# The rest products of single blocks take high and low parts stacked in one operand

**Profiler page.** How to read it: one execution, slowest core, us unless ns; L and a number is a source line. 1 busy time by engine, 2 the same in 40 slices (tenths; PEclk the granted TensorE clock), 3 DMA queues, 4 the chain that set the end, 5 groups by cost and what they waited for, 6 DMA issues and landing times.

```text
span 2676.5 us, 56694 instructions
## 1 busy us (share of the span) xinstructions
PE 2609.0 (97%) x22528; PEld 2222.9 (83%) x22528; DVE 2018.8 (75%) x2976; ACT 1469.4 (55%) x2446; POOL 680.9 (25%) x583
## 2 busy tenths in 40 slices
PE   8999799997999799999999999999999999999999
PEld 8999799997999687888888788788788788778877
DVE  5555687686556688888788888888888878888886
ACT  4444332314666556666666665665656656566564
POOL 0000454640000232232232223223223223222321
PEclk9999899998999899999999999999999999999999
DMA  6554000002556665555555555556555555555552
GB/s 236 192 192 165 36 1 1 1 1 98 185 206 226 199 195 186 174 182 184 173 192 194 174 181 183 176 176 201 182 174 187 179 174 184 182 172 178 177 179 77
DMA packets 250485, 425.18 MB, mean 159 GB/s; under 512 B 17160, under 2 KB 247560, under 8 KB 250120
## 3 DMA queue, kind: packets, MB, share of 16 engines
q1 hardware_dynamic: 250248, 421.93, 47.3%
HBM read 319.09 MB, written 102.78 MB: 158 GB/s over the span
## 4 chain that ended last, share of the span: by engine, by line
PE 63%; DVE 2%; issue 1%; DMA 0%; ACT 0%; DVEq 0%; SPq 0%; ACTq 0%
PE d_bank L1095 50%; PE d_bank L1462 13%; DVE y L1336 1%; DVE y L1291 0%; DVE d_y_res L1306 0%; DMA y<-y_spill 0%; DVE d_v L1298 0%; ACT d_v L1240 0%; ACT y L1241 0%; ACT y L1257 0%; DVE tmp L180 0%; SPq L1134 0%; DVE d_w_hi L155 0%; DVE d_res L1319 0%; DVEq L1041 0%
## 5 line engine op out<-in xcount | busy, mean ns | idle before, releaser
L1095 PE MATMUL d_bank<-d_v,d_w_hi 128*128 128x448 f32 (+7 forms) x7392 | 1325.0, 373 | 19.9 <-DVE d_v L1298 16.3
L1095 PEld LDWEIGHTS d_bank<-d_v,d_w_hi 32*128 32x128 f32 (+2 forms) x7392 | 846.2, 186 | 189.3 <-issue 124.0
L1220 POOL CAST d_v<-d_v 64x896 fp32r<-64x896 f32 x448 | 503.0, 1123 | 1219.2 <-ACT y L1241 1189.1
L1095 PE MATMUL d_bank<-d_v,d_w_lo 32*128 32x416 f32 (+6 forms) x3696 | 802.7, 347 | 0.0
L1257 ACT ACTIVATE y<-d_bank,par 128x448 f32<-128x448 f32 (+1 forms) x1008 | 555.9, 589 | 428.6 <-PE d_bank L1095 422.2
L1336 DVE TENSOR_SCALAR y<-d_bank,par 128x448 f32<-128x448 f32 x896 | 579.5, 678 | 277.0 <-PE d_bank L1095 276.6
L1095 PEld LDWEIGHTS d_bank<-d_v,d_w_lo 32*128 32x128 f32 (+2 forms) x3696 | 433.8, 187 | 10.2
L1462 PE MATMUL d_bank<-y,d_w_out 128*32 128x224 f32 x7168 | 366.6, 355 | 4.2 <-DVE y L1336 1.0
L1462 PEld LDWEIGHTS d_bank<-y,d_w_out 128*32 128x32 f32 x7168 | 210.1, 109 | 154.9 <-ACT y L1257 69.7
L1291 DVE SCALAR_TENSOR_TENSOR y<-y,coef 128x448 f32<-128x448 f32 x336 | 291.0, 893 | 9.2 <-DMA y<-y_spill 9.1
L1246 ACT ACTIVATE d_x_res<-d_y_res,d_coef_sk 128x448 f32<-128x448 f32 x224 | 150.1, 671 | 249.9 <-DVE d_y_res L1306 249.9
(11 more groups left out here) (113 smaller groups left out, 2546.1 us busy)
## 6 DMA issues: line engine op xcount, KB each, us to landing
y<-x_dram SPq DMA_DIRECT2D x84, 672.0 KB, 5.2
y<-y_spill SPq DMA_DIRECT2D x84, 672.0 KB, 6.6
y_spill<-c_y SPq DMA_DIRECT2D x28, 1792.0 KB, 6.3
d_x_res<-xr_dram SPq DMA_DIRECT2D x112, 448.0 KB, 6.1
out_dram<-d_res SPq DMA_DIRECT2D x224, 224.0 KB, 2.1
a_x<-x_dram SPq DMA_DIRECT2D x26, 1792.0 KB, 7.0
d_y_res<-y_spill SPq DMA_DIRECT2D x112, 112.0 KB
y<-x_dram SPq DMA_DIRECT2D x28, 448.0 KB, 3.7
```

The source lines that it names most:

```text
L1095: return nc.tensor.matmul(place_in(to, rows, cols), w, source, **flags)
L1220: nc.gpsimd.tensor_copy(two_rows_of_tiles(ring[half], WT, 2, r), two_rows_of_tiles(ring[half], tile, 2, r)).then_inc(mix_done, 1)
```

**Old kernel.**

- time, median of 3: 2677.6 us (2676.16 to 2678.31)
- profiled execution: its own time: 2678.34 us
- profiled execution: span: 2676.5 us
- granted TensorE clock, mean: 0.989
- busy PE / PEld: 2609.0 (97%) / 2222.9 (83%) us
- busy DVE / ACT / POOL: 2018.8 (75%) / 1469.4 (55%) / 680.9 (25%) us
- chain that ended last: PE 63%, DVE 2%, issue 1%
- rest and main products on that chain (L1095): 50%
- second products on that chain (L1462): 13%
- last stage's first product: 922.3 us

**Computes.**

```python
out = relu(bn(conv1x1(x, w1)))            # 1024 -> 256 channels, 64 images of 14 x 14
out = relu(bn(conv3x3(out, w2)))          # 256 -> 256
out = bn(conv1x1(out, w3))                # 256 -> 1024
x = relu(x + softplus(residual_scale) * out)
# layer 1: 64 models, each on its own 16 channels
per_g = concat(x, the 8 neighbour shifts of x).reshape(b, 64, 9 * 16, h, w)
hdn = relu(einsum('bmchw,mdc->bmdhw', per_g, w1) + b1)       # 144 -> 128 a model
dx = einsum('bmdhw,mcd->bmchw', hdn, w2) + b2                # 128 -> 16
return x + dx
```

**Patch.** For the four groups of an octet that have one rest block (0, 3, 4, 7), a new operand `stack` holds in one 16-row half of a quarter the high part of the block, and in the other half its low part; the rest weights hold the block twice. Two products (high weights, low weights) take the place of three. To build `stack`, eight DMAs a step copy 16-row blocks within SBUF into `blocks` (four issued by ScalarE, four by SyncE), GpSimd copies them into `stack`, and VectorE turns the low halves into differences. The octets are reordered so that groups with one rest block come first, all rest products are 448 columns wide, `lo` of all three tiles comes before the first eviction, and ScalarE evicts position 7 as well.

```diff
-ORDER = (0, 2, 4, 6, 1, 3, 5, 7)
+ORDER = (0, 3, 4, 7, 1, 2, 5, 6)
+SETS = (ORDER[:4], ORDER[4:])
-ACT_EVICTS = 9
+ACT_EVICTS, DVE_EVICTS = 10, 7
...
-        def hid(o, j):
-            return banks[(j % 2 == o) * 4 + j // 2][:, 0:COLS]
+        def hid(j):
+            return banks[(j in SETS[1]) * 4 + j // 2][:, 0:COLS]
...
+        def blocks_at(u):
+            return h[:, HB - 2:HB, :] if u == 1 else blocks
+        def copy_blocks(engine, u, copies):
+            if u >= 2:
+                engine.wait_ge(stack_done, u)
+            for q, j in sorted(enumerate(SETS[0]), key=lambda of: (of[0] + 1) % 2):
+                t, block = (q + 1) % 2, (j + group_blocks(j)[1][0]) % OCT
+                engine.wait_ge(hi_done, 3 * u + t + 2)
+                src = slice(block * GC, block * GC + GC)
+                for copy in copies:
+                    to = block ^ copy
+                    engine.dma_start(blocks_at(u)[to * GC:to * GC + GC, :, :], x_win[src, u % 2, t:t + 2, :])\
+                        .then_inc(block_in[u % 2], 16)
...
@@ sync
             for step in range(STEPS):
+                if step + 2 < STEPS:
+                    copy_blocks(sync, step + 2, (1,))
                 if step >= 1:
                     store(step - 1, 0)
...
                 if step + 4 < STEPS:
+                    sync.wait_ge(block_in[step % 2], 128 * (step // 2 + 2))
                     load_window(step + 4)
@@ gpsimd
                 mix(v_lo, u, 4 * u + 2)
+                pool.wait_ge(mix_done, 4 * u + 4)
+                pool.wait_ge(block_in[u % 2], 128 * (u // 2 + 1))
+                nc.gpsimd.tensor_copy(two_rows_of_tiles(stack, 0, 2, place(u)[1]), as_rows_of_tiles(blocks_at(u)))\
+                    .then_inc(copy_done, 1)
@@ scalar
-                    for t in range(2):
+                    for t in range(WT):
                         relu_and_hi(step + 2, t)
+                    copy_blocks(act, step + 2, (0,))
                 evict(step, 0)
                 evict(step, 2)
-                if ahead:
-                    relu_and_hi(step + 2, 2)
                 evict(step, 4)
                 evict(step, 6)
+                evict(step, OCT - 1)
@@ vector
+            def stack_low(u):
+                dve.wait_ge(copy_done, u + 1)
+                for o in range(2):
+                    at = two_rows(stack, o, place(u)[1], NB)
+                    ins = nc.vector.scalar_tensor_tensor(at, at.bitcast(F32), pv("low"), as_rows(blocks_at(u)[:, o, :]),
+                                                         op0=ALU.mult, op1=ALU.add)
+                ins.then_inc(stack_done, 1)
...
                 if ahead:
-                    lo(step + 2, 0)
+                    for t in range(WT):
+                        lo(step + 2, t)
                 evict(step, 1)
-                if ahead:
-                    lo(step + 2, 1)
                 evict(step, 3)
...
-                if ahead:
-                    lo(step + 2, 2)
-                evict(step, 7)
                 for o in range(2):
                     residual_sum(step, o)
...
+                if ahead:
+                    stack_low(step + 2)
@@ tensor
-            def rest_products(step, o, odd):
+            def rest_products(step, o, two):
                 p, r, _ = place(step)
-                for n, (w, side) in enumerate(((w_hi, v_hi), (w_lo, v_hi), (w_hi, v_lo))):
-                    for q in range(4):
+                steps = ((w_hi, v_hi), (w_lo, v_hi), (w_hi, v_lo)) if two else ((w_hi, stack), (w_lo, stack))
+                for n, (w, side) in enumerate(steps):
+                    for q, j in enumerate(SETS[two]):
...
-                        ins = shifted_product(hid(o, j), w[p % 2][rows, WPP + 2 * o + odd, :], side[rows], tile, r,
-                                              shift, first, start=first, stop=o == 1 and n == 2)
+                        ins = nc.tensor.matmul(hid(j), w[p % 2][rows, WPP + 2 * o + two, :],
+                                               two_rows(side[rows], tile if two else o, r + dr, NB + NB * dc),
+                                               start=o == 0 and n == 0, stop=o == 1 and n == len(steps) - 1)
...
             def first_rests(step):
...
-                rest_products(step, 0, 0)
+                rest_products(step, 0, 1)
                 if step >= 1:
                     pe.wait_ge(comb_done, 4 * step)
-                rest_products(step, 0, 1)
+                pe.wait_ge(stack_done, min(step + 2, STEPS))
+                rest_products(step, 0, 0)
```

More of the change, by code:

```diff
@@ L51 @@
 STEPS = PASSES * CHUNKS
-ORDER = (0, 2, 4, 6, 1, 3, 5, 7)
-PAIRS_WRAPPED = ((2, 4), (3, 5))
+ORDER = (0, 3, 4, 7, 1, 2, 5, 6)
+SETS = (ORDER[:4], ORDER[4:])
+PAIRS_WRAPPED = ((3, 4), (2, 5))
 BANKS = 8
@@ L86 @@
 for _name, _n in (("b1", MT), ("g1", MT), ("be1", MT), ("b2", MT), ("g2", MT), ("be2", MT),
-                  ("b3", KT), ("g3", KT), ("be3", KT), ("rs", 1), ("hid_b", GROUPS), ("out_b", KT)):
+                  ("b3", KT), ("g3", KT), ("be3", KT), ("rs", 1), ("hid_b", GROUPS), ("out_b", KT), ("low", 1)):
     PARAMS[_name] = (_at, _at + _n)
@@ L1048, in layer1 @@
         v_hi, v_lo = v[:, 0, :, :], v[:, 1, :, :]
+        stack_rows = 2 * (RING + 1) + 1
+        stack = sb("d_stack", [P, stack_rows, ROWP], F32R)
+        blocks = sb("d_blocks", [P, 2, COLS], F32)
+        block_in = [sem(f"d_block_in{s}") for s in range(2)]
+        copy_done, stack_done = sem("d_copy_done"), sem("d_stack_done")
         x_win, y_win, h = early.x_win, early.y_win, early.h
@@ L1102, in wait_sums, with as_rows_of_tiles @@
             engine.wait_ge(second_done, 4 * step + 2 * o + half + 1)
+        def as_rows_of_tiles(a):
+            return a.rearrange("p t (r n) -> p t r n", r=2)
+        def blocks_at(u):
[11 more added lines that the diff above has]
+                        .then_inc(block_in[u % 2], 16)
         def as_rows(a):
@@ L1178, in _ @@
                                coef[:, :, :]).then_inc(coef_out, 16)
+            copy_blocks(sync, 0, (1,))
+            sync.wait_ge(block_in[0], 128)
             load_window(2)
+            copy_blocks(sync, 1, (1,))
             sync.wait_ge(coef_out, 32)
@@ L1184, in _ @@
                                                          [[2 * (P - GC), OCT], [2, GC], [1, 2]])).then_inc(sk_in, 16)
+            sync.wait_ge(block_in[1], 128)
             load_window(3)
@@ L1208, in _ @@
         def _(pool):
-            for ring in (v_hi, v_lo):
-                nc.gpsimd.memset(ring[:, 0:v_rows:RING + 1, NB:NB + ROW].bitcast(F32), 0.0).then_inc(zeros_done, 1)
+            for ring, rows in ((v_hi, v_rows), (v_lo, v_rows), (stack, stack_rows)):
+                nc.gpsimd.memset(ring[:, 0:rows:RING + 1, NB:NB + ROW].bitcast(F32), 0.0).then_inc(zeros_done, 1)
                 nc.gpsimd.memset(ring[:, :, 0:NB].bitcast(F32), 0.0).then_inc(zeros_done, 1)
@@ L1221, in mix @@
                                           two_rows_of_tiles(ring[half], tile, 2, r)).then_inc(mix_done, 1)
-            pool.wait_ge(zeros_done, 6)
+            pool.wait_ge(zeros_done, 9)
             for u in range(STEPS):
                 pool.wait_ge(hi_done, 3 * u + 3)
+                if u >= 1:
+                    pool.wait_ge(copy_done, u)
                 mix(v_hi, u, 4 * u)
@@ L1251, in _ @@
                     relu_and_hi(u, t)
+                copy_blocks(act, u, (0,))
             def evict(step, pos, cols=slice(0, COLS)):
@@ L1256, in evict @@
                 k = group_at(step, pos)
-                nc.scalar.activation(h[:, n % HB, cols], hid(pos // OCT, k % OCT)[:, cols], ACT.Relu,
+                nc.scalar.activation(h[:, n % HB, cols], hid(k % OCT)[:, cols], ACT.Relu,
                                      bias=pv("hid_b")[:, k:k + 1]).then_inc(h_act, 1)
@@ L1317, in combine @@
                     if o == half == 0:
-                        dve.wait_ge(h_act, ACT_EVICTS * step + 8)
+                        dve.wait_ge(h_act, ACT_EVICTS * step + 9)
                     nc.vector.scalar_tensor_tensor(res[:, o, columns(half)], acc(o, half), pv("out_b")[:, c:c + 1],
@@ L1328, in _ @@
                     lo(u, t)
+            for u in range(2):
+                stack_low(u)
             for t in range(WT):
@@ L1335, in evict @@
                 k = group_at(step, pos)
-                nc.vector.tensor_scalar(h[:, n % HB, :], hid(pos // OCT, k % OCT), pv("hid_b")[:, k:k + 1], 0.0,
+                nc.vector.tensor_scalar(h[:, n % HB, :], hid(k % OCT), pv("hid_b")[:, k:k + 1], 0.0,
                                         ALU.add, ALU.max).then_inc(h_dve, 1)
@@ L1370, in _, with begins @@
             upper, lower = slice(0, P // 2), slice(P // 2, P)
-            def rest_products(step, o, odd):
+            def begins(step, o, j):
+                return o == 1 or step == 0 and j in SETS[0]
+            def rest_products(step, o, two):
                 p, r, _ = place(step)
```

(75 more changed lines are left out.)

**After the run.** Faster: a run takes 0.85% less time than it did.

The changed kernel took 2657.95 us (median of 4 runs, 2655.42 to 2661.34) against 2677.73 us before: a ratio of 0.9915, 95% interval 0.9901 to 0.9929, 19.8 us less. A second set of six runs gave 0.9921 (0.9902 to 0.9939). The forecast was 2641 us, with 2618 to 2670 as its range.

A forecast was written before the change was run, and what follows sets the result against it. The prediction took TensorE to bound the last stage; 2677.6 us less 52 for the removed rounds plus 15 for width, weight-splitting steps and the start gave 2641 us, with 2618 to 2670 as its range.

The forecast's parts named there:

- That TensorE bounds the last stage, and work off it shortens the step: Last stage, 112 steps near 15.5 us: TensorE busy 199 to 200 of 200 us; removing its work shortens steps.
- The price of a round, 0.21 to 0.25 us and 52 us in all: Last stage: two rounds of four matmuls removed save 0.42 to 0.5 us a step, 47 to 56 us over 112 steps.
- two stretches of a step at an image edge: Last stage timeline: 20 rest matmuls in 2013.66 to 2014.91, 62 ns each; 24 in 2003.42 to 2005.21, 75 ns each.
- Full width of the remaining rest products, 448 columns for a trimmed shape, 5 us: Last stage: untrimmed rests stream 448 columns, 187 ns for 4 concurrent streams, below a round's pace; about 5 us charged.
- VectorE has time for its new work, with 5 us for late steps: Last stage: VectorE ends near 13.9 us of 15.1 and fits; 5 us charged for steps in which it also splits weights.
- the way the forecast named for a slower kernel: Last stage: late VectorE or copy chain delays second sum's bank; TensorE waits 0.6 us every step, 2692 us; slower 0.15.
- the 15 us of its own other charges: Whole-kernel sum: the +15 added after the 52 us saving, from 5 us each for width, weight-splitting steps and the start.
- The start, 5 us once: Start of the last stage: waits for two more GpSimd copies and two more pairs of VectorE operations, 5 us once.

**Why the prediction was right in direction and too high in size.**

**The main cause.** The kernel is faster because TensorE issues two rounds fewer in each of 112 steps of the last stage, a round being four 32-row matmuls that run beside each other on the quarters of the array. With those rounds put back and all else left changed, the step rose from 15.45 to 15.86 us, by 0.39 us on average, and the kernel took 2693.9 us, 0.5% above the kernel before. So the rounds are worth about 44 us, and the rest of the change costs time. In the steps that rest is the width alone: with the rounds put back they took 1735.3 us, first to last, and so did those of the kernel before with only its rest products widened.

**That TensorE bounds the last stage, and work off it shortens the step: right.** It was busy 199.7 of 200 us before and after, and the interior step fell from 15.80 to 15.45 us.

**The price of a round, 0.21 to 0.25 us and 52 us in all: the mis-sized term.** The starts of rounds in the changed kernel lie 0.20 to 0.21 us apart, and the put-back rounds cost 0.39 us a pair: 44 us. The forecast divided two stretches of a step at an image edge by their matmuls, 62 and 75 ns each. That is 0.25 and 0.30 us a round; its lower bound of 0.21 stands in neither. Both stretches held more than rounds: one the wait and the hand-over from the second products, the other the hand-over to them (the last round starts 0.39 us ahead of the second products, an ordinary one 0.20 ahead of the next). They also held rounds with products of 208 columns, which start only 0.11 us apart (2013.66 to 2013.77). Rounds have to be read from start to start, at their own width; a removed one leaves the hand-overs where they were.

A round of four costs TensorE about what one 128-row product of the same width does: 0.20 to 0.21 us a round in the last stage, 50 us / 248 = 0.20 us a matmul in the 1x1 convolutions. In the Trainium skill, "TensorE: Matmul & The Clock Gate", the section on packing small matmuls has row tiles of the array work at the same time. The trace agrees: four such matmuls take the 0.20 us of one.

**Full width of the remaining rest products, 448 columns for a trimmed shape, 5 us: right.** The kernel before with only its rests widened took 0.24% more (0.12 to 0.37), 6.4 us; its step grew by 0.07 us. The changed kernel, with ten rounds a step for twelve, lost 0.04 us of its interior step when its rests were trimmed again, which makes 4 us in all. The forecast's reason was wrong, though. It took a round to be paced by something slower than 448 columns, but rounds of 416 columns start 0.18 to 0.19 us apart and those of 448 columns 0.20: the pace follows the width.

**VectorE has time for its new work, with 5 us for late steps: right in the traces, with a wide spread.** Its busy time in 200 us went from 164.2 to 175.1 us, so from 13.0 to 13.5 us a step, less than the forecast 13.9; the new operation takes 0.67 us, not 0.87. The waits of its evictions for TensorE fell from 30.7 to 13.1 us in 13 steps. Each step was compared with the shortest of three executions, two of the changed kernel and one of a variant that stacks nothing for the first two pieces. Steps more than 0.1 us late added up to 1 and 6 us in the changed kernel and 10 in the variant. In the latest of them, 3.7 us longer than its neighbours and in the variant, TensorE waited 1.83 us for the eviction that frees the bank of the second sum, behind the new differences and a split of weights. That is the way the forecast named for a slower kernel, 0.6 us in every step; it occurs, but in single steps. (Its 2692 us for that case left out the 15 us of its own other charges; with them it would have been 2708.)

**The start, 5 us once: too low.** From the end of the convolution ahead of the stage to the first product with the output weights it grew from 36.4 to 43.9 us, 7.5 us. With no stacking for the first two pieces it was 40.1. So 3.8 us belong to the stack, for which TensorE waits 12.3 us: the second pair of differences ends at 942.5 us, behind block copies of the second piece that SyncE issues from 933.7 us on, once those of the first have landed. The other 3.7 us remained in that variant, where TensorE waited 7.2 us for ScalarE's first evictions, and 2.7 before. The first of them started 4.5 us later: 1.8 us because the third window's data came later, 1.1 for the third high part, moved ahead of the eviction, and 1.5 for the issue of four block copies. The forecast had none of these. In the changed kernel itself no wait for ScalarE shows there; TensorE waits for the stack instead.

**The sum.** 44 us for the rounds, less 6 to 7 for the width, 1 to 6 for late steps and 7.5 for the start leave 24 to 30 us. Measured in the traces, from the end of the third convolution to the last product, the changed kernel gained 28.3 us (1767.4 to 1739.2) in one execution and 23.6 (1743.8) in the other, for 37 forecast. Of that miss 8 us are the rounds and 2.5 the start. The times show less, 19.8 and 18.6 us by the medians. In both profiled executions of the changed kernel one or both 1x1 convolutions ran 2% slower, 5 us each, in code that the change does not touch; the kernel before shows runs 5 and 10 us above its fastest too. The fastest runs of the two kernels, 2676.2 and 2654.1 us, are 22 us apart. Whether the change makes the slower pace more frequent or these few runs only met it more often stays open; three variants of the changed kernel, profiled once each, ran both convolutions at the faster pace.

**What to carry to other kernels.**

Price an operation that you mean to remove from start to start in the middle of a run of its like; a stretch divided by its count also holds the waits and hand-overs at its ends, which remain. Matmuls that run beside each other still cost by their width: 0.18 to 0.19 us a round of four at 416 columns, 0.20 at 448. When work is moved ahead of an eviction or a new operand is built some steps ahead, look at the first steps separately, and at the steps in which the second engine has occasional work: VectorE, whose evictions waited 2.4 us a step before and 1.0 after, held nobody up on an ordinary step, and the latest step was one in which weights were split.

**What the runs showed of the hardware that was not expected.**

A stage of 1344 matmuls of 448 columns runs in one execution at 248 to 249 matmuls in 50 us and in another at 243 to 244, at a granted clock of 1.00 in both, and keeps that pace throughout; its cost is 5 us. It came in the first and in the third convolution, independently of each other, and in the first also in one execution of a program and not in another. One more column in the parameters did not bring it on in the execution that was profiled. What sets it was not found. Total times of one kernel therefore lie on levels 5 us apart, and a difference of that size is read from the stage that was changed.
